# Reordering the TensorE program of a dense graph layer: transposes and second-layer products before the convolution step, and one row sum moved

## The edit

In the loop over tiles 4 to 7 the transpose and the second-layer product now come before the convolution step of that iteration. Behind the loop, two convolution steps that stood before the last tile's second-layer product now stand around it differently: the last product is followed by three convolution steps where two followed it. In batch 0 one row sum (index 2) moves from the C2 stage to a place ahead of `center_w2`.

```diff
                 for i in range(4, NT):
                     step_w1(b, i, False)
-                    step_c3(b, i - 4)
                     transpose_t(b, i - 1)
                     step_w2(b, i - 2)
-                step_c3(b, NT - 4)
+                    step_c3(b, i - 4)
                 transpose_t(b, NT - 1)
                 step_w2(b, NT - 2)
+                step_c3(b, NT - 4)
+                step_w2(b, NT - 1)
                 step_c3(b, NT - 3)
-                step_w2(b, NT - 1)
                 step_c3(b, NT - 2)
                 step_c3(b, NT - 1)
...
                 if first:
+                    done += 1
+                    sum_d(b, done)
                     center_w2()
...
                 for n in range(C2_LAST):
-                    sums = (2, 2, 1)[n] if first else C2_SUMS[n]
+                    sums = (2, 1, 1)[n] if first else C2_SUMS[n]
```

## The computation

```python
h = relu(layernorm(x))
x = x + relu(concat([h, adj @ h / deg]) @ W.T)            # L0
h = relu(layernorm(x))                                    # L1:
H = (adj != 0);  w = adj[0]                               # 0/1 matrix, first row
Dn = 1 / (H @ w);  Be = 1 / H.sum(axis=0)                 # one number per row, per column
t = relu(Dn * (H @ (Be * (H.T @ (h @ W1.T)))) + b1)
t = layer_norm(t) * gamma + beta
y = Dn * (H @ (Be * (H.T @ (t @ W2.T)))) + b2
out = y + h + x
```

## The kernel as it stood

| what | value |
|---|---|
| time, median of 3 runs | 1033.58 us (1032.06 to 1034.04) |
| the profiled execution's own time | 1031.1 us |
| its span in the trace | 1029.1 us |
| TensorE matmul busy | 1014.3 us (99%) |
| TensorE weight load busy | 914.8 us (89%) |
| VectorE busy | 801.7 us (78%) |
| ScalarE busy | 416.8 us (41%) |
| GpSimd busy | 464.9 us (45%) |
| chain that ended last | TensorE 92%, VectorE 4%, issue 2%, ScalarE 1%, GpSimd 1% |

### Profiler output for the unedited kernel

How to read it: one execution, slowest core, us unless ns; L and a number is a source line. 1 busy time by engine, 2 the same in 40 slices (tenths; PEclk the granted TensorE clock), 3 DMA queues, 4 the chain that set the end, 5 groups by cost and what they waited for, 6 DMA issues and landing times.

```text
span 1029.1 us, 20042 instructions
## 1 busy us (share of the span) xinstructions
PE 1014.3 (99%) x6416; PEld 914.8 (89%) x6416; DVE 801.7 (78%) x1673; ACT 416.8 (41%) x995; POOL 464.9 (45%) x956
## 2 busy tenths in 40 slices
PE   7999999999999999999999999999999999999998
PEld 3897988989989899898988999898998989989898
DVE  6879678786987869878698787887878777788773
ACT  2255332363324543255422554235532365323351
POOL 5685533644245442545506455063551735417150
PEclk9999999999999999999999999999999999999999
DMA  9630052500544014520145201461014700241001
GB/s 347 224 123 21 12 174 99 189 22 18 167 134 151 20 41 143 186 99 20 41 143 217 86 2 41 146 240 63 0 53 151 260 25 0 90 135 42 1 1 42
DMA packets 44884, 102.15 MB, mean 99 GB/s; under 512 B 5552, under 2 KB 22192, under 8 KB 44848
## 3 DMA queue, kind: packets, MB, share of 16 engines
q1 hardware_dynamic: 44848, 101.70, 28.8%
HBM read 93.26 MB, written 8.42 MB: 99 GB/s over the span
## 4 chain that ended last, share of the span: by engine, by line
PE 92%; DVE 4%; issue 2%; ACT 1%; POOL 1%; DMA 0%; DVEq 0%; ACTq 0%; SPq 0%
PE acc L596 22%; PE acc L455 16%; PE acc L456 16%; PE acc L541 5%; PE acc L560 5%; PE acc L523 5%; PE acc L521 5%; PE acc L508 5%; PE acc L564 3%; PE acc L536 3%; PE tp L550 3%; PE acc L503 2%; PE acc L493 2%; DVE d_scrap L987 1%; DVE y_sb L1088 0%
## 5 line engine op out<-in xcount | busy, mean ns | idle before, releaser
L455 PE MATMUL acc<-tiles_sb,H 128*128 128x256 f32 (+1 forms) x1024 | 250.1, 285 | 2.8 <-DVE tiles_sb L1190 1.7
L456 PE MATMUL acc<-tiles_sb,H 128*128 128x256 f32 x1024 | 246.6, 281 | 0.0
L596 PE MATMUL acc<-plain_sb,adjT_in 128*128 128x257 f32 x1024 | 223.2, 379 | 0.0
L596 PEld LDWEIGHTS acc<-plain_sb,adjT_in 128*128 128x128 f32 x1024 | 193.1, 189 | 29.3 <-issue 0.5
L455 PEld LDWEIGHTS acc<-tiles_sb,H 128*128 128x128 f32 x1024 | 193.2, 189 | 8.1 <-DVE tiles_sb L1190 3.3
L456 PEld LDWEIGHTS acc<-tiles_sb,H 128*128 128x128 f32 x1024 | 193.1, 189 | 1.5
L836 POOL TENSOR_TENSOR neg_mean<-zero,x_mv 128x1 f32<-128x1 f32 x64 | 19.2, 300 | 237.1 <-DVE x_mv L1136 237.1
L755 ACT ACTIVATE h_sb<-s_sb,nmr,rstd 128x256 f32<-128x256 f32 x64 | 38.4, 600 | 197.8 <-POOL nmr L860 197.8
L455 PE MATMUL acc<-g_sb,HT 128*128 128x256 f32 x512 | 117.9, 278 | 0.3
L456 PE MATMUL acc<-g_sb,HT 128*128 128x256 f32 x512 | 117.1, 277 | 0.0
L523 PE MATMUL acc<-HT,g_sb 128*128 128x512 f32 x256 | 100.4, 392 | 0.0
(11 more groups left out here) (113 smaller groups left out, 2030.5 us busy)
## 6 DMA issues: line engine op xcount, KB each, us to landing
adj_in<-in_adj SPq DMA_DIRECT2D x64, 512.0 KB, 5.8
adjT_in<-in_adj_t SPq DMA_DIRECT2D x64, 512.0 KB, 3.6
x_sb<-in_x SPq DMA_DIRECT2D x32, 256.0 KB, 4.5
out<-s_sb SPq DMA_DIRECT2D x64, 128.0 KB, 3.9
cT_raw<-in_x_t SPq DMA_DIRECT2D x28, 256.0 KB, 3.9
wrow<-in_adj SPq DMA_DIRECT2D x8, 512.0 KB, 5.7
mean_row<-means SPq DMA_DIRECT2D x7, 512.0 KB, 3.6
w_raw<-in_w SPq DMA_DIRECT2D x3, 512.0 KB, 5.0
```

The source lines that it names most:

```text
L455: nc.tensor.matmul(acc(key, t)[:, 0:wide], lhs, hi, start=opens, stop=False)
L456: last = nc.tensor.matmul(acc(key, t)[:, 0:F], lhs, lo, start=False, stop=closes)
L596: last = nc.tensor.matmul(acc("A", i)[:, 0:F + 1], adjT_in[:, i % SLOTS, k, :], zb1[:, k, :], start=(k == 0), stop=(k == NT - 1))
```

## A guess before measuring

TensorE was taken to bound the dense stages, with only its waits able to move. The terms 3.1 + 1.0 + 1.1 - 2.2 gave 3.0 us saved, so 1030.6 us, range 1027.8 to 1032.8.

## On the chip

The edit saved 0.51% of the run time.

The changed kernel took 1027.49 us (median of 6 runs, 1026.29 to 1028.74) and the kernel before 1032.53 us beside it: ratio 0.9949, 95% interval 0.9936 to 0.9962. The forecast counted from the first three runs of the kernel before, 1033.58 us, and all six give 1032.53: of the 3.1 us between forecast and measured time, 1.05 us come from that and 2.0 us from the gain. The profiled execution has a span of 1025.2 us after 1029.1 us.

What follows compares the result with a forecast made beforehand.

Steps and rivals of the forecast that it cites:

- the wait of the last convolution step: End of every batch: TensorE's wait for the last tile's low part vanishes, some 0.4 us in 8 batches, 3.1 us saved.
- the waits for GpSimd's split: Convolution steps in the dense stages: two TensorE waits for GpSimd's split vanish, 1.0 us saved.
- the wait in front of batch 0's first dense product: Batch 0: moving the row sum into VectorE's idle stretch removes TensorE's wait for VectorE, 1.1 us saved.
- new wait at tile 4: Tile 4 of each batch: tile 2's second-layer product waits for VectorE's bank drain, about 0.3 us, some 2.2 us lost.
- the new wait in every iteration of the loop: Loop over 4 tiles, 8 batches: VectorE's lag returns, 9.6 us lost against 5.2 saved, about 1038 us; chance of slower 0.07.

Runs made afterwards that it cites:

- the four experiments in their order above: Changed kernel: old order at tile 4 (1023.90 us); two steps behind last product (1030.97 us). Kernel before: GpSimd's split earlier (1029.87 us); row sum moved alone (1031.22 us).

## Looking back

### Why the prediction had the way right and the size wrong

The main cause of the gain (1027.49 us after 1032.53): TensorE bounds the kernel, and three kinds of its waits went away. Measured one at a time, by the length of TensorE's stages, the wait of the last convolution step was worth 3.85 us, the waits for GpSimd's split 3.50 us and the wait in front of batch 0's first dense product 1.1 to 1.2 us; a new wait at tile 4 took 3.2 us back. That makes 5.3 us, and 5.5 us were measured over these stages. (A convolution step, `step_c3`, is 16 products with one tile of the second dense layer's result, which must be split into a high and a low part first; GpSimd makes the low part, VectorE that of the last tile.) The forecast had 3.1, 1.0 and 1.1 us less 2.2 us, which is 3.0. All four signs were right, and the term that was far off is that of GpSimd's split.

- **The waits for GpSimd's split: the step that failed.** The forecast took 1.0 us in two waits from the profile's table of TensorE's product waits, as if that table were complete; both are in batch 0. Removing them was worth 3.50 us: with nothing but GpSimd's split moved ahead of five other small operations, and TensorE's program unchanged, the dense stages of the kernel before became 3.50 us shorter, 0.28 us in each of batches 1 to 7, where the table has no row, and 1.58 us in batch 0. The change removed the same waits by its order: in its trace no convolution step starts late behind a second-layer product. The reason why the table misses them: a product is listed with 0.28 us but gives way to the next after 0.12 us, so a wait that ends before the modelled end of the product ahead leaves no idle time and is not listed. The Trainium skill says in "Perfetto Trace Analysis" (Tensor Engine Instruction) that the end of a TensorE instruction in a profile is estimated from its size, not observed. The trace agrees, with a product 0.17 us late and no idle time beside it.
- **The weight loads' waits would have shown the count.** Their table in the kernel before has the rows

```profile
PEld acc L455 <- DVE tiles_sb L1190: 3.3, 8, 0.4
PEld acc L455 <- POOL tiles_sb L932: 2.4, 8, 0.9
...
PEld acc L455 <- issue: 0.7, 1, 0.7
```

  The second row has one wait for GpSimd's split in each batch. The third is one more of batch 0, which the product table gives to GpSimd: nine waits, where the forecast counted two. The totals (3.3 us for VectorE's split, 3.1 us for GpSimd's) are still short of the 3.85 and 3.50 us that the removal of each gave.
- **The wait of the last convolution step for the last tile's low part.** The forecast was that 16 more products behind the last second-layer product would cover the chain through VectorE and ScalarE, worth 3.1 us. The mechanism was right, and the size was 3.85 us: with two convolution steps behind that product instead of three, the changed kernel's dense stages became 3.85 us longer and the wait was back in all 8 batches. The 0.8 us that were missing are the restart: after the wait the second product follows at 0.22 us instead of 0.12, 0.1 us in each batch.
- **The moved row sum.** Forecast 1.1 us, because VectorE stands idle where the sum was put. Alone, in one execution, it shortened the stage ahead of the first dense product by 1.07 us, with the whole change by 1.17 us, and nothing was given back behind it.
- **The new wait at tile 4.** The forecast was that TensorE would reach the second-layer product of tile 2 ahead of VectorE's drain of its bank, at a cost of 2.2 us. It does, in all 8 batches. The changed kernel with the convolution step put back ahead of the transposes in the iteration of tile 4 alone took 1023.9 us (ratio to the kernel before 0.9917, 0.9901 to 0.9934), 3.6 us less than with the whole change; its dense stages were 2.65 us shorter although a wait of 0.6 us had come back in batch 0. So the new wait had cost 3.2 us, 0.4 in each batch against a forecast 0.3. At the place itself, without a wait the product follows the start of the transposes by 0.35 us, and here by 0.71. It is luck that this error hid part of the others: 3.3 us of gain more than forecast stand against 1.0 us more cost.
- **The rival, the new wait in every iteration of the loop.** It would have cost 9.6 us and made the kernel slower. It does not occur: in the changed kernel the weight loads' waits for that join are 8, one in each batch:

```profile
PEld acc L560 <- DVE y_sb L1092: 2.6, 8, 0.3
```

The 0.50 us that batch 1's first stage took longer are no price of the change. TensorE waits there for VectorE's first join, which starts 5.21 us behind the stage's first product in the kernel before and 5.71 us in the changed one; from that join on, the stage lasts 7.86 to 7.88 us in all six traces of this study. The join is the first instruction of VectorE's loop over batches 1 to 6, and what varies is the time from the branch into that loop to the next instruction, 4.24 to 5.20 us: 4.56 us in the kernel before, 5.06 us in the changed one, and 4.58 us in the changed kernel with two convolution steps behind the last product. Why that time varies stays open.

### What to carry to other kernels

When TensorE is listed as busy for 99% of the span, read its waits from the distance between the starts of two products at the place, and from the weight loads, before summing the table of product waits: here the listed 1.0 us was 3.5 us. A new order of steps can remove waits and bring a new one at a single iteration, where the pipeline begins and another engine is still behind; such an iteration can keep its old order (here worth another 2.65 us by the stages, 3.6 us by the times). A small operation that the bounding engine waits for, such as GpSimd's split, can also be moved ahead in the program of the engine that makes it, which leaves the order of the bounding engine alone (here 3.5 us by the stages).

### What the runs showed of the hardware that was not expected

When a convolution step had waited for a split, TensorE lost about 0.10 us more before it was back at its pace: the first product is listed with 0.38 us instead of 0.28, and the second starts 0.22 us behind it instead of 0.12. Beside waits of 0.17 to 0.38 us this is a fifth and more of the loss. It is not so at every wait: at tile 4 the second second-layer product stands 0.22 us behind the first after the wait, and 0.21 us where there is none.

The same 128 products of C4 ran at one of two paces, for a whole stage, at the same granted clock. The stretches of C4 of batch 2 before and after the change (us, then busy time of PE, PEld, DVE, ACT and POOL, granted clock, DMA share, GB/s):

```profile
384.11:398.73 14.62, 14.62 (x129) 14.62 (x130) 14.48 (x25) 4.04 (x9) 7.33 (x7) 1.00 0.34 96
```

```profile
381.45:396.63 15.18, 15.18 (x129) 15.18 (x129) 14.52 (x26) 3.93 (x9) 5.58 (x6) 1.00 0.37 101
```

From the 17th product to the end of the stage the starts stand 0.113 us apart in the first and 0.118 us in the second. In the six profiled executions (the kernel before, the changed one, and the four experiments in their order above) 1, 2, 0, 2, 1 and 3 of the 8 batches had the slower pace, about 0.55 us each. No cause was found. Together with the first stages of batch 0 (19.08 to 19.99 us in the same executions) and of batch 1 (12.76 to 13.70 us) this is a scatter of 1 us and more in the span, so gains of 1 us are better read from the stage than from the time.
